# Two layers of cross-attention on one core: row scores by row tiles, and a new opening

### What is the reference?

```python
# layer 0; bit_quant(W) = clip(round(W / (gamma + 1e-5)), -1, 1) * gamma, gamma = mean(|W|)
xn = layer_norm(x, ln_gamma, ln_beta)
q, k, v = xn @ bit_quant(Wq).T + bq, context @ bit_quant(Wk).T + bk, context @ bit_quant(Wv).T + bv
probs = softmax(einsum("bqhd,bkhd->bhqk", q, k) * 16 ** -0.5)          # 16 heads of 16
x = x + einsum("bhqk,bkhd->bqhd", probs, v).reshape(B, T, C) @ bit_quant(Wo).T + bo
# layer 1
normed = x * rsqrt(mean(x * x) + 1e-6) * norm_w
q, k, v = normed @ wq, context @ wk, context @ wv                       # 16 heads of 64
x = x + (softmax(einsum("bqhd,bkhd->bhqk", q, k)) @ v).reshape(B, T, 1024) @ wo
```

### Which lines change?

Row scores are computed from the high parts alone, in row tiles of the array. In layer 0 four heads use 32 rows each, from gathered copies `QR` and `KR`, and fill the four banks of `mps` and `sps`. In layer 1 two heads use 64 rows each, and twelve heads of a batch are run so; the heads 8 to 11 remain whole-array matmuls. The order of the projections and the banks that they use change with it: `mT1`, `xT0`, `q0`, `K0` and `xT1` move to the banks of `mps`, `oT1` and `V0.2` to `ops`, and layer 1's output projection is cut in two. In the opening the weights of keys are loaded and made ternary first, then those of queries; the others follow later. Four key tiles of layer 1 are projected among batch 0's row scores. The score matmuls contract over 97 and 65 rows in place of 128, so that fewer tiles are filled with zeros.

```diff
-LAYER1 = ("V1.3", "mT1", "V1.4", "V1.5", "oT0", "oT1", "O1")
-AHEAD = ("xT0", "q0", "K0.0", "K0.1", "V0.0", "V0.1", "V0.2")
...
+LAYER1 = ("V1.3", "V1.4", "mT1", "V1.5", "oT0", "O1")
+AHEAD = ("xT0", "q0", "K0.0", "K0.1", "V0.0", "V0.1")
+PROJ_TURNS = (
+    ["V1.3", "V1.4", "V1.5"]
+    + ["K1.0", "O0", "V0.0", "K1.1", "oT0"]
+    + ["V0.1", "K1.2", "q1.0", "q1.1", "K1.3", "V1.0", "K1.4", "V1.1", "K1.5", "K1.6", "O1", "K1.7", "V1.2"]
 )
...
+ROW_TURNS = ["mT1", "xT0", "q0", "K0.0", "K0.1", "xT1"]
...
+        def row_bank(i):
+
+            return mps[0:T, i, 0:S] if i < 2 else sps[0:T, i - 2, 0:S]
...
+            load_w0(1, WkT0)
+            load_w0(0, WqT0)
...
+            load_w0(2, WvT0)
...
+            def gather_rows0(n):
+
+                sp.wait_ge(qh0_ready, n * 2 + 2)
+                for q in range(4):
+                    sp.dma_start(QR[32 * q:32 * q + 32, :, :, :], qh0[q:P:4, :, :, :]).then_inc(qr_in, 16)
+                sp.wait_ge(k0_hi, n * 2 + 2)
+                for q in range(4):
+                    sp.dma_start(KR[32 * q:32 * q + 32, :, :], kh0[q:P:4, :, :]).then_inc(kr_in, 16)
...
-            def row_scores(layer, h, b):
-
-                if h >= 2:
-                    pe.wait_ge(max_done[layer], b * H + h - 1)
-                if layer == 1:
-                    pe.wait_ge(k_lo[1], b * H + h + 1)
-                    q, k = qA[:, h, :], KA[:, h, :]
-                else:
-                    q, k = q0[0:96, h % 2, h // 2, :], K0[0:96, h // 2, :]
-                pe.matmul(mps[0:T, h % 2, 0:S], q, k, start=True, stop=True).then_inc(max_full[layer], 1)
+            def rows0(i, b):
+
+                if b is not None:
+                    t, head = divmod(i, 2)
+                    if i == 0:
+                        pe.wait_ge(qr_in, b * 64 + 64)
+                        pe.wait_ge(kr_in, b * 64 + 64)
+                    else:
+                        pe.wait_ge(max_done[0], b * H + 4 * i)
+                    for q in range(4):
+                        r = slice(32 * q, 32 * q + 32)
+                        pe.matmul(row_bank(q), QR[r, t, head, :], KR[r, t, :], start=True, stop=True,
+                                  tile_position=(32 * q, 0)).then_inc(max_full[0], 1)
+
+            def rows1(heads, b):
+
+                pe.wait_ge(qh1_ready, b * 2 + 1 + heads[0] // 8)
+                taken(pe, f"K1.{heads[-1] // 2}", b)
+                if heads[0] > 0:
+                    pe.wait_ge(max_done[1], b * H + heads[0])
+                elif b < LAST:
+                    pe.wait_ge(max_done[0], (b + 1) * H + H)
+                for h in heads:
+                    r = slice(64 * (h % 2), 64 * (h % 2) + 64)
+                    pe.matmul(row_bank(h % 4 if h < QUADS else h % 2), qh1[r, h // 8, h % 8 // 2, :], KA[r, h, :],
+                              start=True, stop=True, tile_position=(64 * (h % 2), 0)).then_inc(max_full[1], 1)
+
+            def row1(h, b):
+
+                pe.wait_ge(qA1_in, b * 64 + 64)
+                pe.wait_ge(k_lo[1], b * H + h + 1)
+                pe.wait_ge(max_done[1], b * H + (h - 3 if h < QUADS + 2 else h - 1))
+                pe.matmul(row_bank(h % 2), qA[:, h, :], KA[:, h, :], start=True, stop=True).then_inc(max_full[1], 1)
...
+                    taken(pe, "xT1", n)
+                    rows0(0, m)
                     if m is not None:
                         value_tile0(1, m, 1 - parity)
-                    key_tile1(2, n, parity)
-                    rows0(range(2, 4), m)
+                    k1(2)
+                    if b is None:
+                        pe.wait_ge(w1_lo, 2)
                     queries1(0, n)
-                    rows0(range(4, 6), m)
+                    rows0(1, m)
...
                     value_tile1(0, n, parity)
-                    rows0(range(10, 12), m)
                     key_tile1(4, n, parity)
-                    rows0(range(12, 14), m)
+                    rows0(3, m)
+                    value_tile1(1, n, parity)
                     key_tile1(5, n, parity)
-                    rows0(range(14, H), m)
-                    value_tile1(1, n, parity)
+                    rows1(range(0, 4), n)
+                    key_tile1(6, n, parity)
...
             transpose_x(0, 0)
-            weight_sums()
-            pe.wait_ge(w0_ok, 4)
-            queries0(0)
+            weight_sums(0)
+            pe.wait_ge(w0_ok, 1)
             pe.wait_ge(ctx_split, 1)
             for t in range(2):
                 key_tile0(t, 0, 0)
+            pe.wait_ge(w0_ok, 2)
+            queries0(0)
+            weight_sums(1)
+            pe.wait_ge(w0_ok, 3)
             for c in range(3):
                 value_tile0(c, 0, 0)
-            pe.wait_ge(q0_in, 96)
+            pe.wait_ge(w1_lo, 1)
+            for i in range(4):
+                key_tile1(i, 0, 0)
+                rows0(i, 0)
+            transpose_max0(0)
...
+            weight_sizes(0)
+            ternary(1, 1)
+            x_hi(0, 0)
+            ternary(0, 2)
```

More of the change, by code:

```diff
@@ L48, with bank_turns @@
 RMS_EPS = 1e-6
-LAYER1 = ("V1.3", "mT1", "V1.4", "V1.5", "oT0", "oT1", "O1")
-AHEAD = ("xT0", "q0", "K0.0", "K0.1", "V0.0", "V0.1", "V0.2")
[L54 to L58, removed]
-)
[L60 to L81, removed]
+LAYER1 = ("V1.3", "V1.4", "mT1", "V1.5", "oT0", "O1")
[4 more added lines that the diff above has]
+    + ["V0.1", "K1.2", "q1.0", "q1.1", "K1.3", "V1.0", "K1.4", "V1.1", "K1.5", "K1.6", "O1", "K1.7", "V1.2"]
+)
+ROW_TURNS = ["mT1", "xT0", "q0", "K0.0", "K0.1", "xT1"]
+EARLY = ("xT0", "K0.0", "K0.1", "q0", "V0.0", "V0.1", "K1.0", "K1.1", "K1.2", "K1.3")
+def bank_turns(body, last):
+    order = [(name, 0) for name in EARLY if name in body]
+    for n in range(last + 2):
+        for name in body:
+            batch = n - 1 if name in LAYER1 else n + 1 if name in AHEAD else n
+            if 0 <= batch <= last and (name, batch) not in order[-4 * len(body):]:
+                order.append((name, batch))
+    return {of: (at % 2, at // 2) for at, of in enumerate(order)}
 def build(nc, x, ctxT, WqT0, bq, WkT0, bk, WvT0, bv, WoT0, bo, ln_g, ln_b, wq1, wk1, wv1, wo1, norm_w, out):
@@ L167, in build @@
         wtmp0 = prob[:, 0:4, 0:C]
-        rec0 = sb("rec0", [P, 2, 2 * T], F32)
-        rcp0 = sb("rcp0", [P, 2, 2 * T], F32)
-        on0 = sb("on0", [P, 4, T], F32)
+        spare = wraw0[:].rearrange("p k n -> p (k n)")
+        rec0, rcp0, on0 = (spare[:, 4 * T * i:4 * T * i + 4 * T] for i in range(3))
+        rec0, rcp0 = (v.rearrange("p (i t) -> p i t", i=2) for v in (rec0, rcp0))
+        on0 = on0.rearrange("p (s t) -> p s t", t=T)
         o32_0 = sb("o32_0", [P, 4, T], F32)
@@ L178, in build @@
         ol1 = sb("ol1", [P, 8, T], F16)
+        key_const_in = sem("key_const_in")
         const_in = sem("const_in")
-        w0_in = sem("w0_in")
+        w0_in = [sem(f"w0_in{i}") for i in range(4)]
         w1_in = [sem(f"w1_in{i}") for i in range(2)]
@@ L196, in build @@
         proj_read = [sem(f"proj_read{i}") for i in range(2)]
+        row_full = [sem(f"row_full{i}") for i in range(2)]
+        row_read = [sem(f"row_read{i}") for i in range(2)]
+        out_full = [sem(f"out_full{i}") for i in range(2)]
+        out_read = [sem(f"out_read{i}") for i in range(2)]
         ctx_in = sem("ctx_in")
@@ L273, in _ @@
             for j in range(4):
[L274 to L286, removed]
+                sp.dma_start(wraw0[32 * j:32 * j + 16, 6:10, :], wo_heads[j]).then_inc(w0_in[3], 16)
             def load_w1(i, w):
@@ L294, in _ @@
             load_w1(0, wk1)
-            load_w1(1, wq1)
+            for j in range(4):
+                sp.dma_start(bvp[32 * j:32 * j + 16, :], bv[j]).then_inc(const_in, 16)
+            sp.dma_start(nwp[:], norm_w).then_inc(const_in, 16)
+            sp.dma_start(bob[0:T, :], bo.broadcast_to([T, C])).then_inc(const_in, 16)
             def copy_kb1(n):
@@ L309, in gather_queries0 @@
             def gather_queries0(n):
-                sp.wait_ge(ql0_ready, n + 1)
+                sp.wait_ge(ql0_ready, n * 2 + 2)
                 for rows, half in ((0, qh0), (32, qh0), (64, ql0)):
[L313 to L316, removed]
+                    sp.dma_start(q0[rows:rows + 32, :, :, :], half[:]).then_inc(q0_in, 16)
             def double_queries1(n):
@@ L395, in take, with weight_sums @@
             def take(name, b):
[L397 to L402, removed]
+                bank, full, read, before = place(name, b)
+                pe.wait_ge(read, before)
+                return bank, full
+            def weight_sums(half):
+                if half:
+                    pe.wait_ge(gam_ok, 1)
                 pe.wait_ge(setup_ones, 1)
-                pe.wait_ge(w_sum, 4)
-                pe.matmul(mps[:, 0, 0:4], ones[:], wsum[:], start=True, stop=True).then_inc(gam_mm, 1)
+                pe.wait_ge(w_sum, 2 * half + 2)
+                two = slice(2 * half, 2 * half + 2)
```

(166 more changed lines are left out.)

270 lines of the change are left out of this document (141 added, 129 removed).

### What does the profiler show before the change?

One profiled execution on the slowest core, in us unless ns is written; L12 is line 12 of the kernel. 1 busy time (PEld: TensorE's weight loads), 2 busy tenths in 40 slices (PEclk: granted clock), 3 DMA queues, 4 the chain that ended last, 5 costly groups with the idle time before them and its releaser, 6 DMA issues.

```text
span 1630.7 us, 50696 instructions
## 1 busy us (share of the span) xinstructions
PE 1564.1 (96%) x20674; PEld 1184.5 (73%) x20674; DVE 1048.5 (64%) x2621; ACT 1130.9 (69%) x2501; POOL 907.6 (56%) x1007
## 2 busy tenths in 40 slices
PE   2699999999999999999999999999999999999998
PEld 1377777777777777777777777777777777777776
DVE  4666666666666666666666666666666666666653
ACT  2477667777667777667777667777767777767764
POOL 6356565556565556565556565556565555565553
PEclk8699999999999999999999999999999999999999
DMA  4322332232332232332232332332332332332211
GB/s 123 83 51 51 64 57 50 54 59 47 64 58 49 54 63 43 63 63 45 55 65 43 61 63 44 59 62 42 61 63 44 62 58 47 57 63 49 49 24 37
DMA packets 153990, 91.68 MB, mean 56 GB/s; under 512 B 90417, under 2 KB 152993, under 8 KB 153761
## 3 DMA queue, kind: packets, MB, share of 16 engines
q1 hardware_dynamic: 153760, 88.46, 27.7%
HBM read 21.32 MB, written 3.67 MB: 15 GB/s over the span
## 4 chain that ended last, share of the span: by engine, by line
PE 76%; DMA 10%; SPq 3%; ACT 3%; DVE 3%; issue 3%; POOL 2%; POOLq 0%; ACTq 0%; DVEq 0%
PE proj L467 15%; PE proj L453 13%; PE mps L491 11%; DMA K<-kh 9%; PE proj L573 5%; PE proj L479 5%; PE ops L537 5%; PE ops L544 5%; PE sps L515 5%; PE sps L520 4%; PE sps L521 3%; SPq L307 2%; PE proj L418 2%; POOL kl L1229 2%; PE proj L410 1%
## 5 line engine op out<-in xcount | busy, mean ns | idle before, releaser
L1229 POOL TENSOR_TENSOR KA<-k,KA 64x375 f16<-64x375 f32 x512 | 459.8, 898 | 338.1 <-ACT k L781 310.5
L1032 DVE TENSOR_REDUCE mx<-mps 112x1 f32<-112x375 f32 x1024 | 516.1, 543 | 202.6 <-PE mps L491 202.3
L838 ACT ACTIVATE prob<-sps 128x448 f32<-128x448 f32 (+1 forms) x768 | 400.0, 541 | 137.9 <-PE sps L515 83.4
L780 ACT ACTIVATE KA<-proj 64x375 f16<-64x375 f32 x512 | 244.1, 477 | 88.7 <-PE proj L453 85.7
L544 PE MATMUL ops<-V,prob 128*64 128x65 f32 (+3 forms) x6144 | 199.8, 222 | 0.0
L520 PE MATMUL sps<-qA,KA 128*128 128x112 f16 (+1 forms) x1536 | 197.8, 216 | 1.3 <-ACT prob L838 0.7
L521 PE MATMUL sps<-qB,KB 128*128 128x112 f16 (+1 forms) x1536 | 196.1, 215 | 0.0
L544 PEld LDWEIGHTS ops<-V,prob 128*64 128x64 f32 (+3 forms) x6144 | 186.5, 130 | 9.4
L520 PEld LDWEIGHTS sps<-qA,KA 128*128 128x128 f16 (+1 forms) x1536 | 159.8, 110 | 25.2 <-ACT prob L838 7.2
L521 PEld LDWEIGHTS sps<-qB,KB 128*128 128x128 f16 (+1 forms) x1536 | 159.8, 110 | 10.0
L453 PE MATMUL proj<-ctxh,wh 128*128 128x375 f16 x512 | 166.5, 325 | 0.3 <-ACT k L781 0.3
(11 more groups left out here) (119 smaller groups left out, 3182.7 us busy)
## 6 DMA issues: line engine op xcount, KB each, us to landing
KB<-KA SPq DMA_DIRECT2D x64, 375.0 KB, 5.5
qA<-qh SPq DMA_DIRECT2D x128, 112.0 KB, 2.5
ctx<-in_ctxT SPq DMA_DIRECT2D x32, 375.0 KB, 5.4
K<-kh SPq DMA_DIRECT2D x64, 187.5 KB, 4.6
K<-kl SPq DMA_DIRECT2D x32, 187.5 KB, 4.5
x<-in_x SPq DMA_DIRECT2D x32, 112.0 KB, 2.1
q<-qh SPq DMA_DIRECT2D x128, 28.0 KB, 1.9
out<-xout SPq DMA_DIRECT2D x32, 112.0 KB, 3.1
```

The source lines that it names most:

```text
L780: nc.scalar.activation(KA[r, 2 * t + half, :], bank[r, 0:S], ACT.Copy)
L838: nc.scalar.activation(prob[0:rows, u % NPROB, :], sps[0:rows, u % 2, 0:G], ACT.Exp, scale=SCALE1 if layer else SCALE0).then_inc(exp_done[ ...
L1032: nc.vector.tensor_reduce(mx[layer][0:T, at:at + 1], mps[0:T, h % 2, 0:S], AX.X, ALU.max).then_inc(max_done[layer], 1)
L1229: nc.gpsimd.tensor_tensor(out, a, hi, ALU.subtract).then_inc(done, 1)
```

### What were the times without the change?

| | before |
|---|---|
| median of 3 runs | 1633.63 us (1632.91 to 1634.18) |
| profiled execution, its own time | 1632.77 us |
| its span | 1630.7 us |
| TensorE (PE) busy | 1564.1 us, 96% |
| weight loads (PEld) | 1184.5 us, 73% |
| VectorE (DVE) | 1048.5 us, 64% |
| ScalarE (ACT) | 1130.9 us, 69% |
| GpSimd (POOL) | 907.6 us, 56% |

### Did it help?

Change in run time: -3.1%.

The changed kernel takes 1584.09 us (median of 4 runs, 1579.75 to 1585.39) against 1633.28 us of the kernel before beside it: a ratio of 0.9693, 95% interval 0.9674 to 0.9712, or 49 us less. The prediction was 1573 us with a range of 1535 to 1612.

What follows compares the result with a forecast made beforehand. The prediction took TensorE to bound the loop. From 1633.6 us it took 50 us for the loop and 10 us for the opening, giving about 1573 us, range 1535 to 1612.

Steps and rivals of the forecast that it cites:

- What bounds the loop: Loop: TensorE bounds it, busy 48.5 us in a 49 us batch, so TensorE time removed counts.
- VectorE was expected to keep up: Loop: VectorE follows, as its 5.8 us a batch of waiting for row scores exceeds what is removed.
- The loop's gain, 1.6 us a batch: Loop's row scores: tiles save about half of 3.0 us a batch, some 50 us over 31 batches.
- The share counted for six pairs: Layer 1's twelve tiled heads: half of 6 x 0.17 us saved, about 0.5 us a batch.
- The wait for the keys' copies: Loop: the short wait should go, as copies of high parts are freed from GpSimd's subtraction; no size given.
- The opening, 10 us,: Opening: keys first, earlier gather and maxima back to back under four key tiles save about 10 us.
- The way to slower: Loop: serial row tiles and some 20 array-draining switches at 0.1 us add 2 us a batch; about 1685 us, slower 0.08.

### Why the prediction held, and which step of it missed

The main cause of the 49 us is the row tiles of layer 0. With these alone replaced by whole-array matmuls, and all else left as changed, the kernel took 1610.49 us, 26.4 more than the changed kernel's 1584.09, and TensorE was busy 28.9 us longer in the loop. Behind it come the opening, 10.7 us, and 12.0 us less idle time of TensorE in the loop, most of it a wait for copies.

Layer 1's tiles pay in another way: they keep its row scores off the doubled queries. With them alone replaced by whole matmuls that wait for those queries, the kernel took 1698.15 us; TensorE waited 65.3 us for the queries and was busy 44.5 us longer, at a mean granted clock of 0.96 instead of 0.99. With them replaced by whole matmuls on queries padded with zeros, which need no doubled copy, busy time in the loop stayed the same (1457.9 us against 1457.2). So they save no array time; they avoid a cost that the new order brings, and no run shows a gain by them over the kernel before. With both layers' tiles replaced, and the wait for the queries, the kernel took 1666.24 us, 33 more than the kernel before.

**What bounds the loop.** Called TensorE, rightly: it was busy for 48.49 of 49 us before and is for 47.52 of 47.6 after. In the whole loop its idle time was 17.4 us before and is 5.4 after. VectorE was expected to keep up with groups of four maxima, and did: TensorE shows no listed wait for maxima between 100 and 1500 us.

**The loop's gain, 1.6 us a batch: this is the term that was mis-sized.** It counted the 32 row scores of a batch as 14 steps of one matmul each (four groups of four tiles, six pairs, four single heads), 3.0 us less, and halved that for groups and pairs alike, because each tile still loads its weights and the array is switched. Measured were 1.37 us (48.55 to 47.18), and only 0.98 of them are TensorE's busy time. In the trace the four matmuls of a group start within 0.02 us of each other, loads included, so overlap is full. What is lost is lost around a visit to the tiles: 0.10 us before a group and about 0.14 behind it (0.30 less one step of 0.16), and much the same for two pairs (0.55 us less two steps of 0.16). A group of four falls from 0.64 to 0.40 us, four of them by 0.96 a batch; undoing them cost 0.92, where the halved sum had about 1.0 for them. A pair has only one matmul to save, and the visit eats it: a lone pair costs 0.39 us in tiles against 0.32 whole, and with the last four heads of layer 1 back to whole matmuls the time was the same (1583.18 us) and busy time in the loop 3.2 us less. The share counted for six pairs, about 0.5 us a batch, did not appear: with all of them whole, on padded queries, busy time rose by 0.02 us a batch. The Trainium skill, "TensorEngine Tiling (Array Packing)", Key Properties, says that tiles run loads and matmuls in parallel and that a change of tiling mode drains the array; the trace agrees with both, at about 0.24 us for a visit here.

**The wait for the keys' copies** was named but given no time. It was 10.4 us in all, some 0.34 us a batch, and is gone. That is most of the 0.39 us a batch by which TensorE's idle time fell, and it stands in for part of what the pairs did not give; so it is partly luck that the loop came close to the forecast. The reason given, that copies of high parts alone are free of GpSimd's subtraction, was wrong: with the copies held back until GpSimd's subtraction was done, as before, the kernel took 1579.77 us and did not wait. The copies are 46.9 KB and land in 2.0 us where those before were 187.5 KB and landed in 4.6; that their size removed the wait is likely, but the new order around them was not tried apart.

**The opening, 10 us,** from weights of keys first, an earlier gather, and maxima running back to back under four key tiles, was sized well: 10.7 us, from 101.5 to 90.8 us at the first transpose of layer 1's maxima. Batch 0's row scores start at 29.3 us instead of 35.9, which is most of it. The stretch of row scores and maxima itself shrank little, from 10.1 to 9.4 us, with the four key tiles now inside it. No run tried the parts singly.

**The end** was in no term of the sum: 4.6 us longer in the profiled execution. Both rows are windows, first of the changed kernel, then of the kernel in which only the keys' copies wait for GpSimd, whose end has the same code; the third figure from the end is the granted clock:

```profile
1558.00:1562.00 4.00, 4.00 (x48) 3.72 (x50) 0.00 (x0) 2.46 (x5) 0.00 (x0) 0.52 0.00 0
```

```profile
1553.00:1577.00 24.00, 17.51 (x327) 15.18 (x327) 3.54 (x11) 8.04 (x17) 4.21 (x5) 1.00 0.12 26
```

Behind a wait of 1.8 us for the copy of the last batch's transposed maxima the granted clock was near half in the first, and the end took 28.7 us; in the second it stayed at 1.00 behind a wait of 1.7 us, and the end took 24.4. So 4.3 of the 4.6 us differ between executions of the same code, and go with the clock; they are not the change's.

**The sum.** Loop 42.5 instead of 50, opening 10.7 instead of 10, end +4.6 instead of 0: 48.6 us less in the spans where 60 were forecast.

**The way to slower** that was feared, tiles one after the other with 20 switches of 0.1 us, was half real: eight visits a batch at 0.23 to 0.24 us are about 1.9 us, near the 2 us named, but full overlap in groups of four pays for them. The change could still have lost time in a way that was not seen: the new order with whole matmuls that wait for the doubled queries is 33 us slower than the kernel before.

### What carries over to other kernels?

Price a visit to row tiles as a fixed cost plus one matmul: at 375 columns four tiles earned (0.40 us against 0.64), a pair did not. Ask also what a tile form no longer has to wait for: here reading the queries directly, without their doubled copy, was worth more than any array time once the order had moved row scores forward. Separate the two by the engine's busy and idle time over the loop, as a run's time alone mixes them. When a wait vanishes, test the reason by putting the old wait back, as with the copies, before crediting it.

### What did the runs show of the hardware that was not expected?

A fill of one partition costs as much as one of all: GpSimd's 1 x 6000 fill of `KB` took 5.09 us, the 128 x 6000 one before 5.10. So filling one row of `KB` in place of the tile shortened nothing by itself; what went there are two further fills of 1 x 3000, together 5.25 us before. And a tiny VectorE instruction, started while that row was filled, ended only with the fill. GpSimd and VectorE in the opening of the changed kernel:

```profile
18.09 5.09 POOL L1325 MEMSET KB<- 1x6000 f16 x1
...
18.59 0.16 DVE L1167 TENSOR_SCALAR gam<-ops 128x2 f32<-128x2 f32 x1 [0.74 <-PE ops L436]
18.78 4.42 DVE L1168 TENSOR_SCALAR thr<-gam 128x2 f32<-128x2 f32 x1
```

The same instruction took 0.17 us at 7.53 us. The one before it, which reads PSUM, ran in 0.16 us during the fill; the one from SBUF to SBUF ended with it at 23.20 us. The Trainium skill, "SBUF — State Buffer", Who interferes with whom, calls the port pair of these two engines an exclusive lock; the trace fits it, and no run moved the fill, though the chain of the opening goes through this instruction for 4.43 us.

The granted clock is a cost of its own behind a wait: with layer 1's row scores whole and waiting for the doubled queries, the kernel ran at a mean of 0.96 against 0.99, with a stretch at 0.50 (1.2 GHz) behind a wait of 2.13 us in the batch looked at. In its loop TensorE was busy 44.5 us longer for the same number of matmuls, beside the waits themselves.
